# One mixture-of-experts vision block: the last tiles of the expert stage cut to half size, and tokens paired on partitions so that output stores are 1536 B in one piece

## What was changed

1. The expert stage takes 48 tiles of 512 slots and then nine of 256 (`SMALL` comes to 9), in place of 56 of 512. A small tile has half of the blocks of 128 slots in every step; its weights are loaded and split as for a full one. The nine are written out one by one instead of in a loop, and in them ScalarE splits the weights before the slots and VectorE does the same. The tile table is computed in three parts (28 tiles, 20 tiles, nine small ones) instead of two halves.
2. The two tokens of a partition are now neighbours (2p and 2p + 1) instead of p and p + 98. For this TensorE reads the pooled pixels and the attention rows at every second word, and ScalarE's copy of the attention rows writes at every second word.
3. In the last stage the second addition writes to a buffer of its own (`yo`, four slots), and each store moves 1536 B in one piece; the addition waits until the store of four groups before has landed.

```diff
-ETILES = (2 * T + NE * (ST - 1)) // ST
-EARLY = ETILES // 2
+SH = ST // 2
+ETILES = 48
+SMALL = (2 * T + NE * (SH - 1)) // SH - 2 * ETILES
+TILES = ETILES + SMALL
+EARLY = 28
...
+        yo, end = carve(end, HT, [YSL, GG, D])
...
-        o_out = sem("o_out")
+        o_out = sems("o_out", YSL)
...
+        def blocks(n):
+
+            return SQ if not isinstance(n, int) or n < ETILES else SQ // 2
+
+        def before(n):
+
+            return SQ * n if not isinstance(n, int) else SQ * min(n, ETILES) + SQ // 2 * max(n - ETILES, 0)
+
+        def landed(n, i):
+
+            return 64 * i if not isinstance(n, int) else 64 * min(i, ETILES // 2) + 32 * max(i - ETILES // 2, 0)
...
+                    act.copy(ats[0:VH, s, :, :].rearrange("p g (x t) -> p g t x", t=2),
+                             p_kd[0:VH, :, HALF:HALF + TOK].rearrange("p g (t x) -> p g t x", t=2)).then_inc(ats_done, 1)

...
+                    def every_second(t):
+
+                        a = at + TOK * (t // 2) + t % 2
+                        return pcr[:, a:a + TOK - 1:2]
...
                         for t in range(first, last):
-                            pe.matmul(p_qk[0:HT, C * t:C * t + C], pcr[:, at + HT * t:at + HT * t + HT], gram[:, 0:C],
+                            pe.matmul(p_qk[0:HT, C * t:C * t + C], every_second(t), gram[:, 0:C],
                                       start=True, stop=True)
...
                     pe.wait_ge(pl_in[s], 8 * (b - s) + 16)
                     for t in range(2):
-                        pe.matmul(p_m[0:HT, GC * t:GC * t + GC], ats[:, s, 0, HT * t:HT * t + HT], wvp[:, 0, :],
+                        pe.matmul(p_m[0:HT, GC * t:GC * t + GC], ats[:, s, 0, t:t + TOK - 1:2], wvp[:, 0, :],
                                   start=True, stop=False)
-                        mm = pe.matmul(p_m[0:HT, GC * t:GC * t + GC], ats[:, s, 1, HT * t:HT * t + HT],
+                        mm = pe.matmul(p_m[0:HT, GC * t:GC * t + GC], ats[:, s, 1, t:t + TOK - 1:2],
                                        wvp[:, 1, :], start=False, stop=True)
                     mm.then_inc(g_ps, 1)
...
+                def load_x(row, s, nq=SQ):
+
+                    sp.dma_start(xin[:, s, 0:nq, :], slots_d[bass.ds(row, 128 * nq), :].rearrange("(p q) n -> p q n", q=nq))\
...
                 tiles(EARLY, ETILES)
+                sp.wait_ge(tab_d, TABLED[2])
+                for n in range(ETILES, TILES):
+                    row, e = place(n)
+                    sp.wait_ge(ypr_done, 2 * n - 2)
+                    load_x(row, n % 2, blocks(n))
+                    sp.wait_ge(w1_lo, 2 * n - 2)
+                    load_w1(e, n % 2)
+                    sp.wait_ge(ys_b, n - 1)
+                    load_w2(e, n % 2)
...
+                    w = 128 * blocks(n)
                     for m in range(3):
                         if not first:
                             pe.wait_ge(hid_done, 3 * n + m - 2)
-                        dst = (p_qk, p_m, p_qd[:, 0, :])[m][:, :]
+                        dst = (p_qk, p_m, p_qd[:, 0, :])[m][:, 0:w]
                         head = slice(128 * m, 128 * m + 128)
                         tail = slice(HID + 128 * m, HID + 128 * m + 128)
-                        pe.matmul(dst, w1r[:, 0, head], xtr[:, 0, 0, :], start=True, stop=False)
-                        pe.matmul(dst, w1r[:, 0, head], xtr[:, 1, 0, :], start=False, stop=False)
-                        pe.matmul(dst, w1r[:, 1, head], xtr[:, 0, 0, :], start=False, stop=False)
-                        pe.matmul(dst, w1r[:, 0, tail], xtr[:, 0, 1, :], start=False, stop=False)
-                        pe.matmul(dst, w1r[:, 0, tail], xtr[:, 1, 1, :], start=False, stop=True).then_inc(hid_ps, 1)
+                        pe.matmul(dst, w1r[:, 0, head], xtr[:, 0, 0, 0:w], start=True, stop=False)
+                        pe.matmul(dst, w1r[:, 0, head], xtr[:, 1, 0, 0:w], start=False, stop=False)
+                        pe.matmul(dst, w1r[:, 1, head], xtr[:, 0, 0, 0:w], start=False, stop=False)
+                        pe.matmul(dst, w1r[:, 0, tail], xtr[:, 0, 1, 0:w], start=False, stop=False)
+                        pe.matmul(dst, w1r[:, 0, tail], xtr[:, 1, 1, 0:w], start=False, stop=True).then_inc(hid_ps, 1)

                 def output(n, i, s, first=False):
                     pe.wait_ge(w2_ld[s], 48 * i + 48)
                     pe.wait_ge(hid_done, 3 * n + 3)
...
                     pair(i)
-                hidden(ETILES - 1)
-                output(ETILES - 1, ETILES // 2 - 1, 1)
+                for n in range(ETILES - 1, TILES):
+                    hidden(n)
+                    if n + 1 < TILES:
+                        turn(n + 1, (n + 1) // 2, (n + 1) % 2)
+                    output(n, n // 2, n % 2)
...
+                for n in range(ETILES, TILES):
+                    tile(n - 1, (n - 1) // 2, 1 - n % 2)
+                    weight_high(n, n // 2, n % 2)
+                    highs(n)
+                tile(TILES - 1, (TILES - 1) // 2, (TILES - 1) % 2)
...
+                        table(dve, (n - 6) // 2, n % 2)
+                with dve.Fori(6, ETILES // 2 - 1) as i:
                     for s in range(2):
                         step(2 * i + s, i, s)
-                turned(ETILES - 1, 1)
-                weight_low(ETILES - 1, 1)
-                results(ETILES - 2, ETILES // 2 - 1, 0)
-                results(ETILES - 1, ETILES // 2 - 1, 1)
+                for n in range(ETILES - 2, TILES):
+                    if n + 1 < ETILES:
+                        turned(n + 1, (n + 1) % 2)
+                        weight_low(n + 1, (n + 1) % 2)
+                    elif n + 1 < TILES:
+                        weight_low(n + 1, (n + 1) % 2)
+                        turned(n + 1, (n + 1) % 2)
+                    results(n, n // 2, n % 2)
+                    if n + 2 < TILES:
+                        centred(n + 2, (n + 2) // 2, n % 2)

...
-        out_v = out.rearrange("b (h p) n -> (b h) p n", p=HT)
+        out_v = out.rearrange("b (p t) n -> b p (t n)", p=HT)
...
-                with dve.Fori(0, NT // GG // YSL) as i:
+                def group(i, s, first=False):
+
+                    g = YSL * i + s
+                    dve.wait_ge(yin_ld[s], 8 * GG * (i + 1))
+                    dve.tensor_tensor(yin[:, s, :, 0, :], yin[:, s, :, 0, :], yin[:, s, :, 1, :], ALU.add)\
+                       .then_inc(sum0, 1)
+                    if not first:
+                        dve.wait_ge(o_out[s], 16 * i)
+                    dve.wait_ge(sum0, g + 1)
+                    dve.tensor_tensor(yo[:, s, :, :], h2v[:, bass.ds(GG * g, GG), 0:D], yin[:, s, :, 0, :], ALU.add)\
+                       .then_inc(sum1, 1)
+
+                for s in range(YSL):
+                    group(0, s, first=True)
+                with dve.Fori(1, NT // GG // YSL) as i:
+                    for s in range(YSL):
+                        group(i, s)
+
+            @block.scalar
+            def _(act):
+                with act.Fori(0, NT // GG // YSL) as i:
                     for s in range(YSL):
                         g = YSL * i + s
-                        dve.wait_ge(yin_ld[s], 8 * GG * (i + 1))
-                        rows = h2v[:, bass.ds(GG * g, GG), 0:D]
-                        dve.tensor_tensor(yin[:, s, :, 0, :], yin[:, s, :, 0, :], yin[:, s, :, 1, :], ALU.add)\
-                           .then_inc(sum0, 1)
-                        dve.wait_ge(sum0, g + 1)
-                        dve.tensor_tensor(rows, rows, yin[:, s, :, 0, :], ALU.add).then_inc(sum1, 1)
-
-            @block.scalar
-            def _(act):
-                with act.Fori(0, NT // GG) as g:
-                    act.wait_ge(sum1, g + 1)
-                    act.dma_start(out_v[bass.ds(GG * g, GG)].rearrange("t p n -> p t n"),
-                                  h2v[:, bass.ds(GG * g, GG), 0:D]).then_inc(o_out, 16)
-                act.wait_ge(o_out, 16 * (NT // GG))
+                        act.wait_ge(sum1, g + 1)
+                        act.dma_start(out_v[bass.ds(GG // 2 * g, GG // 2)].rearrange("b p n -> p b n"),
+                                      yo[:, s, :, :].rearrange("p (b t) n -> p b (t n)", t=2)).then_inc(o_out[s], 16)
+                for s in range(YSL):
+                    act.wait_ge(o_out[s], 16 * (NT // GG // YSL))
```

More of the change, by code:

```diff
@@ L213, in vit_block @@
         padi, end = carve(end, 128, [NE + SPARE, SQ], I32)
-        tab, end = carve(end, 128, [2 * NE + ETILES], I32)
-        tabf, end = carve(end, 128, [2 * NE + ETILES])
+        tab, end = carve(end, 128, [2 * NE + EARLY], I32)
+        tabf, end = carve(end, 128, [2 * NE + EARLY])
         seen, end = carve(end, 128, [NE])
-        eno, end = carve(end, 128, [ETILES])
-        cx, end = carve(end, 128, [2, 8, NE])
+        eno, end = carve(end, 128, [TILES])
+        cx, end = carve(end, 128, [3, 8, NE])
         tl, end = carve(end, 128, [2, EARLY, NE])
@@ L475, in scatter @@
```

(146 more changed lines are left out.)

30 lines of the change are left out of this document (13 added, 17 removed).

## The program it belongs to

```python
pooled = x.reshape(64, 12, 14, 16, 14, 16).sum(axis=(3, 5))
h = einsum('bcij,ce->bije', pooled, channel_weights).reshape(64, 196, 192)
h = h + attention(layernorm(h))          # 12 heads of 16, 44 random features each
u = layernorm(h)
scores, idx = top_k(u @ Wg, 2)           # 8 experts
g = gelu(einsum('bsd,edh->bseh', u, W1) + b1)      # 192 -> 384, exact gelu
y = einsum('bseh,eho->bseo', g, W2) + b2           # 384 -> 192
h = h + sum(softmax(scores)[..., None] * take(y, idx), axis=2)
```

## Where the time went without the edit

| | before |
|---|---|
| median of 3 runs | 1604.6 us |
| the profiled execution: its own time | 1603.72 us |
| its span | 1602.0 us |
| TensorE (matmul) busy over the span | 1155.7 us (72%) |
| VectorE busy | 1145.3 us (71%) |
| ScalarE busy | 808.1 us (50%) |
| GpSimd busy | 652.0 us (41%) |
| bytes moved by DMA | 302.45 MB, mean 189 GB/s |
| TensorE busy, 1200 to 1240 us (expert stage) | 38.90 of 40 us |
| DMA share, 1200 to 1240 us | 0.73 |
| DMA share, 1550 to 1602 us (last stage) | 0.91 |

### Profiler output for the unedited kernel

How to read it: one execution, slowest core, us unless ns; L and a number is a source line. 1 busy time by engine, 2 the same in 40 slices (tenths; PEclk the granted TensorE clock), 3 DMA queues, 4 the chain that set the end, 5 groups by cost and what they waited for, 6 DMA issues and landing times. The chain is left out here.

```text
span 1602.0 us, 28090 instructions
## 1 busy us (share of the span) xinstructions
PE 1155.7 (72%) x7909; PEld 943.0 (59%) x7909; DVE 1145.3 (71%) x2540; ACT 808.1 (50%) x2225; POOL 652.0 (41%) x691
## 2 busy tenths in 40 slices
PE   0303243245789999999999996799999999999500
PEld 0203122133458777877778775688888888888400
DVE  5685988989766878778787884477565655656385
ACT  1433323343146666666666663466666666676300
POOL 6000000000123267777777776365676444444300
PEclk9999999999999999999999999799999999999855
DMA  9999999997000111111111111566777666666399
GB/s 379 426 425 381 401 404 422 370 425 272 3 1 2 53 64 40 41 39 39 42 39 41 38 41 41 153 200 190 239 230 210 188 189 179 188 175 184 121 345 334
DMA packets 150891, 302.45 MB, mean 189 GB/s; under 512 B 53105, under 2 KB 117027, under 8 KB 140067
## 3 DMA queue, kind: packets, MB, share of 16 engines
q1 hardware_dynamic: 100012, 244.46, 42.8%
q0 software_dynamic: 23280, 42.66, 8.0%
q10 hardware_dynamic: 27527, 14.48, 3.0%
HBM read 242.30 MB, written 58.88 MB: 188 GB/s over the span
## 5 line engine op out<-in xcount | busy, mean ns | idle before, releaser
L1854 POOL DMA_INDIRECT y_d<-work x224 | 217.4, 971 | 230.7 <-ACT work L1698 175.4
L1043 DVE TENSOR_REDUCE h<-h 128x14 f32<-128x3584 f32 x63 | 244.5, 3881 | 73.8 <-DMA h<-in_x_dram 73.8
L473 POOL DMA_INDIRECT slots_d<-h,work x256 | 251.8, 983 | 68.3 <-issue 64.5
L1666 PE MATMUL p_qt<-us,work 128*128 128x192 f32 x1344 | 231.8, 329 | 14.3 <-issue 14.3
L1666 PEld LDWEIGHTS p_qt<-us,work 128*128 128x128 f32 x1344 | 216.9, 190 | 27.8 <-issue 27.8
L848 ACT ACTIVATE h<-h 128x256 f32<-128x256 f32 x294 | 117.4, 400 | 228.9 <-DMA h<-in_x_dram 122.4
L780 POOL TENSOR_TENSOR work<-work 98x528 f32<-98x528 f32 x128 | 136.3, 1065 | 142.1 <-ACT work L950 77.6
L1771 DVE TENSOR_TENSOR xtr<-p_kd,xtr 128x512 fp32r<-128x512 f32 x112 | 71.7, 682 | 141.0 <-ACT xtr L1715 141.0
L1489 PE MATMUL p_qt<-kuw,work 128*98 128x104 f32 x1536 | 147.8, 253 | 1.2 <-ACT work L960 1.2
L1489 PEld LDWEIGHTS p_qt<-kuw,work 128*98 128x98 f32 x1536 | 145.7, 165 | 3.1 <-ACT kuw L933 1.3
L1705 ACT ACTIVATE work<-p_qk,work 128x512 f32<-128x512 f32 x56 | 38.6, 690 | 159.2 <-PE p_qk L1657 156.3
(11 more groups left out here) (289 smaller groups left out, 2847.9 us busy)
## 6 DMA issues: line engine op xcount, KB each, us to landing
h<-in_x_dram SPq DMA_DIRECT2D x84, 1792.0 KB, 13.1
work<-slots_d SPq DMA_DIRECT2D x56, 400.0 KB, 3.6
work<-y_d SPq DMA_DIRECT2D x64, 294.0 KB
us<-in_L_ffn_W_dram SPq DMA_DIRECT2D x56, 288.0 KB
us<-in_L_ffn_W_dram SPq DMA_DIRECT2D x56, 192.0 KB
us<-in_L_ffn_W_dram SPq DMA_DIRECT2D x112, 96.0 KB
out_dram<-h ACTq DMA_DIRECT2D x32, 294.0 KB
work<-in_L_ffn_b_dram SPq DMA_DIRECT2D x56, 96.0 KB
```

The costliest lines, as they stand in the source:

```text
L473: pool.indirect_dma_start(out=slots_d[:, :], out_offset=bass.IndirectOffsetOnAxis(ap=hbi[:, k, n:n + 1], axis=0), in_=h2v[:, n, :], in_off ...
L1043: dve.tensor_reduce(strips[:, r % RING, s, :], xt[:, s, :].rearrange("p (k j l) -> p j k l", k=PATCH, l=PATCH), AX.XY, ALU.add).then_inc(p ...
L1666: mm = pe.matmul(p_qt[:, q // 2, D * (q % 2):D * (q % 2) + D], hid[:, m, 128 * q:128 * q + 128], w2t[:, s, m, :], start=(m == 0), stop=(m ...
L1854: pool.indirect_dma_start(out=y_d[:, :], out_offset=bass.IndirectOffsetOnAxis(ap=ydst[:, s, q:q + 1], axis=0), in_=ys[:, s, q, :], in_offs ...
```

## On the chip

Faster: a run takes 0.66% less time than it did.

| | before | after |
|---|---|---|
| median time, 4 runs each | 1605.12 us | 1595.1 us (1592.93 to 1596.47) |
| ratio after / before, 95% interval | | 0.9934 (0.9919 to 0.995) |
| span of the profiled execution | 1602.0 us | 1594.4 us |

The kernel is 10 us faster. The forecast was 1579 us, with a range of 1567 to 1592; the result lies outside it.

The account below looks back on a forecast made before the run. The prediction took TensorE to bound the expert stage and DMA the last stage. Tiles (-18), stage end (-5), stores (-3.5) and table work (+1) took 1604.6 to 1579 us, range 1567 to 1592.

Parts of the forecast that it names:

- the end of the expert stage: Last hidden matmul to next stage's first load, 15.3 us: half an output, two weighted blocks and two scatters less, 5 us off.
- The eight full tiles: Expert stage: eight full tiles go, at 8.70 us each, 69.6 us off.
- The small tiles: Expert stage: nine small tiles at 5.7 us each, 51 us, set by unhalved weight work; range 5.0 to 7.0 us each.
- The stores of 1536 B: Last stage, DMA-saturated: 6,272 stores at some 64 ns take 57 us less engine time, 3.6 us on 16 engines; 3.5 taken.
- The strided reads and the attention stage: Attention stage with projection weight loads at every second word: no term in the sum, 0 forecast up to first output matmul.
- The forecast's strongest rival: Projection's strided weight loads, 164 ns in 512 records, take a third more: 28 us, giving 1607 us; no separate chance given.
- The sum: Whole kernel: 1604.6 less 18 (tiles), 5 (stage end) and 3.5 (stores), plus 1 (VectorE table work), gives 1579 us.

## Afterwards

### Why the prediction was wrong

**The main cause: a wait that the forecast left at its old length, without a reason.** It took the end of the expert stage, from the last hidden matmul to the next stage's first load, as work that shrinks with the tile, and took 5 us off. That work did shrink, from 12.9 to 8.0 us between the start of the last output and the start of GpSimd's drain at the barrier. But the drain itself, the instruction with which GpSimd ends its part of the stage, grew from 1.04 to 9.05 us, all of it with every other engine waiting. So this end took 3 us more instead of 5 us less. With 14 useless indirect DMAs (and the waits for them) added to GpSimd from the middle of the stage on, the drain was 1.53 us and the kernel took 1587.7 us instead of 1595.1, a time inside the forecast's range of 1567 to 1592.

The small tiles had lowered the number of GpSimd's indirect DMAs from 480 to 466, and the drain changed with this number: three kernels with 466 drained for 9.045 us each, whether their last sends stood in a loop or were written out and whichever way tokens and stores were laid out; one with 474 drained for 8.07, one with 482 for 1.53. The number alone does not fix the length: 480 gave 1.04 us in the two kernels with 56 full tiles and 1.53 in the one with 14 more.

What the engine does in those 9 us isn't shown: the last scatter's packets were over by 1497.3 us, the drain began at 1497.8, and no DMA moved during it. The Trainium skill, "DMA: Bandwidth & Descriptors", section "SWDGE vs HWDGE vs iDMA", says that for DMAs issued from GpSimd its own cores write the descriptors into rings, in software. Upkeep of those rings would fit a cost that follows the number of DMAs and not the code. It is not proven: no run shows the rings, and the extra DMAs also differed in where they stood, the 8 earlier (1093 to 1268 us) than the 14 and 16 (1261 to 1445 us).

**The eight full tiles: right.** 69.6 us were taken off for eight tiles at 8.70 us. The stretch from the first output matmul of the expert stage to the last tile's output fell by 13.1 us, with nine small tiles at 56.7 us in it, so 69.8 us had gone.

**The small tiles: mechanism right, size missed.** The forecast said 5.7 us each, set by the chain of ScalarE's and VectorE's work on the weights and not by the 4.35 us of TensorE. The undisturbed ones took 5.6 us (1458.39 to 1463.98), and this is the chain of one, from the matmuls' end at 1457.5 to the next ones' start at 1461.06:

```profile
1457.82 0.47 ACT L1766 ACTIVATE work<-p_qd,work 128x256 f32<-128x256 f32 x1
...
1458.17 0.84 ACT L1787 CAST w1r<-us 128x768 fp32r<-128x768 f32 x1
...
1458.89 0.39 ACT L1777 CAST xtr<-p_kd 128x256 fp32r<-128x256 f32 x1
1459.04 0.56 DVE L1855 TENSOR_TENSOR w1r<-us,w1r 128x384 fp32r<-128x384 f32 x1 [1.53 <-ACT w1r L1787]
1459.16 0.38 ACT L1778 CAST xtr<-p_kd 64x256 fp32r<-64x256 f32 x1
...
1459.63 0.55 DVE L1857 TENSOR_TENSOR w1r<-us,w1r 64x384 fp32r<-64x384 f32 x1
...
1460.21 0.75 DVE L1839 TENSOR_TENSOR xtr<-p_kd,xtr 128x256 fp32r<-128x256 f32 x2
...
1461.06 0.36 PE L1710 MATMUL p_qk<-xtr,w1r 128*128 128x256 f32 x1 [0.49 <-issue]
```

But nine took 56.7 us, not 51. Left out was the step from full to small (7.6 us, as a full output stands in it: 2 us), and the loads: with a tile every 5.6 us the weights come just in time or late. ScalarE waited for W1 in three tiles, 0.3, 1.6 and 0.7 us, and three tiles took 6.0 to 6.4 us and one 8.2. In that one came the 1.6 us, and TensorE, idle for 2.2 us just before, then ran its 15 hidden matmuls partly at its lower clock level (granted 0.66 on average from 1468 to 1473 us), in 3.3 instead of 2.0 us. In the five other kernels with small tiles the clock did not fall and the same tile took 6.8 to 7.1 us; their nine took 55.0 to 55.7 us, still 4 us or more over.

**The stores of 1536 B: the price of a packet was about right, the gain did not reach the end.** The forecast took 57 us of engine time off, 3.6 us on 16 engines, and held that a saturated stage gives it back. The store queue's share fell from 33.2% of 86 us to 30.7% of 85 us, which is 39 us of engine time or 2.5 us on 16: 62 ns for each of 6,720 packets. The forecast had 64 ns and 6,272; it left out 448 small packets that its 12,992 before had held. The stage did not end sooner: with pairing and stores alone the kernel took 1604.73 us, and its ratio to before was 0.9995 (0.9986 to 1.0005). What changed is who goes first. These are the queues in 40 us in the middle of the stage, before (1535 to 1575) and after (1530 to 1570):

```profile
q1 hardware_dynamic: 4123, 11.10, 69.0%
q10 hardware_dynamic: 4131, 3.06, 22.6%
```

```profile
q1 hardware_dynamic: 3544, 9.52, 59.2%
q10 hardware_dynamic: 3356, 4.81, 32.1%
```

Loads and stores move about equally many packets, so a store packet of twice the size takes bandwidth from the loads. That is a reading of these counts; no run sets it apart. It fits the Trainium skill, "DMA: Bandwidth & Descriptors", section "Queues, rings and completion order", by which an engine goes round the queues it has work for packet by packet; a packet there is a bundle of typically 9 to 17 descriptors, so equal counts would follow if the bundles of both queues are equally long. The load in the chain of waits took longer, before and after:

```profile
1569.72 6.01 DMA work<-y_d
...
1587.63 0.96 DVE h L1907
```

```profile
1571.64 7.17 DMA work<-y_d
...
1590.18 0.96 DVE work L1985
```

Counted from the stage's start, the last addition came after 73.3 us before and after 83.1 now. It goes with the stores: with the small tiles alone it was 74.3, in the five other kernels with the new stores 83.4 to 85.1. Before, 13.4 us of stores were still queued behind it, in full flow; now 3.3 us are left, in which the engines are more than half idle (the last slices of the stage's DMA line fall from 358 to 130 and 142 GB/s). The middle is 1% faster (358 against 354 GB/s), and the slack end takes that back.

The wait that the change adds, of an addition for the store of four groups before, is not what holds the stage. In VectorE's waits (us in total, times, longest) the second addition waited only for the first one, never over 0.2 us, before and after:

```profile
DVE h L1907 <- DVE work L1904: 5.0, 32, 0.2
```

```profile
DVE work L1985 <- DVE work L1980: 4.4, 28, 0.2
```

**The strided reads and the attention stage: right to price them at nothing.** The forecast's strongest rival was that weight loads at every second word take a third longer, 28 us in all. They took 168 ns instead of 164, and the stage stayed at 519.3 us.

**The sum.** Of the 26 us forecast, 8 went to the drain, 4 to 5 to the small tiles and 3.5 to the stores: about 10 us were left, and the medians are 10.0 us apart. That it closes so well is in part luck, since the start of the expert stage alone moves by some us from kernel to kernel.

### What to carry to other kernels

Where a stage ends in a barrier, look in the timeline for the stretch in which nothing runs, and at the drain of each engine on the barrier's line, before and after a change: a change in the number of GpSimd's indirect DMAs went with 8 us there, here against the change. When tiles are made smaller, price them by the chain that doesn't shrink with them, then add the step into the first one and the loads that now have less time. A cheaper transfer in a saturated stage shifts bandwidth between queues; ask which of them the end waits for.

### What the runs showed of the hardware

- GpSimd's drain behind indirect DMAs took 9.05, 8.07, 1.53 and 1.53 us with 466, 474, 480 and 482 of them in the program, and 1.04 with the 480 of the kernel before. It repeated to the nanosecond across kernels with 466 (9045 ns in three). Why it is long is open.
- The barrier at the end of the attention stage, behind the first 210 indirect DMAs, had a like gap in every kernel: in the kernel before, the drain ended 8.2 us after the last of them was issued (at 991.2 us), where at the end of the expert stage the drain of 1.04 us ended 3.6 us after its last one and that of 9.05 us 11.6 us after.
- TensorE's clock rose for the first time between 460.0 and 470.0 us in eight kernels (461.6, 468.5, 469.3, 468.7, 462.8, 469.1, 460.0 and 470.0), and differently where the program up to there was the same.
- Late in the expert stage it fell to the lower level for some 3 us in one kernel of six with small tiles, behind 2.2 us in which TensorE waited.
